# A selective-scan layer: C products in pairs in odd steps, projection pieces in even steps

## The diff under test

C groups are multiplied two in each odd step and none in an even one, and a half chunk's last group no longer falls into the first step of the half chunk after the next. All pieces of the projections start in even steps. The slots and the waits of the side jobs on TensorE, ScalarE and GpSimd are set to match.

```diff
--- before.py
+++ after.py
@@ -197,12 +197,11 @@
         BC_JOB = (12, 15)
         UT_JOB = (18, 22, 23, 26)
         BT_JOB, UNIT_JOBS = 19, 31
-        XZ_SLOT = ((0, 2), (5, 7), (10, 12), (15, 17), (20, 22), (89, 92), (100, 102), (105, 107))
-        DT_SLOT = (25, 41, 57, 73)
-        BC_SLOT, BC_SPAN = (35, 51), 4
-        DT_SPAN = 3
-        UT_SLOT = (67, 83, 86, 97)
-        BT_SLOT = 70
+        XZ_SLOT = ((0, 2), (4, 6), (8, 10), (12, 14), (16, 18), (86, 88), (98, 100), (104, 106))
+        DT_SLOT, DT_SPAN = (22, 38, 54, 70), 3
+        BC_SLOT, BC_SPAN = (32, 48), 3
+        UT_SLOT, UT_SPAN = (64, 80, 82, 94), (2, 2, 1, 1)
+        BT_SLOT = 66
         TURN_SLOT = (112, 116)
         STAT_AT = {32: 0, 34: 1, 36: 2, 38: 3}
         AGGR_AT = {40: 0, 42: 1, 44: 2, 46: 3}
@@ -221,8 +220,8 @@
                     at[XZ_SLOT[i][b]] = (base + XZ_JOB[i] + b, 1)
             for j in range(JB):
                 for b in range(CB):
-                    at[DT_SLOT[j] + 5 * b] = (base + DT_JOB[j] + b, DT_SPAN)
-                at[UT_SLOT[j]] = (base + UT_JOB[j], 1)
+                    at[DT_SLOT[j] + 4 * b] = (base + DT_JOB[j] + b, DT_SPAN)
+                at[UT_SLOT[j]] = (base + UT_JOB[j], UT_SPAN[j])
             for b in range(CB):
                 at[BC_SLOT[b]] = (base + BC_JOB[b], BC_SPAN)
             at[BT_SLOT] = (base + BT_JOB, 1)
@@ -500,7 +499,8 @@
                     for i in range(JB + 1):
                         yield
                         times_sigmoid(q, i)
-                        yield from wait_steps(4)
+                        yield from wait_steps(3)
+                    yield from wait_steps(2)
                     for j in range(JB):
                         yield from wait_steps(3)
                         if norm_next and j >= 2:
@@ -510,11 +510,11 @@
                             variance(c)
                         elif norm_next and j >= 2:
                             normalise(c, 2 * j - 3)
-                        yield from wait_steps(4)
+                        yield from wait_steps(2)
                         yield from softplus(q, j)
-                    yield
+                        yield from wait_steps(2)
                     times_sigmoid(q, JB + 1)
-                    yield from wait_steps(10)
+                    yield from wait_steps(12)
                     times_sigmoid(q, JB + 2)
                     yield from wait_steps(6)
                     times_sigmoid(q, JB + 3)
@@ -722,26 +722,22 @@
                         take_xz(q, i, 1)
                         yield
                         plus_one(q, i)
-                        yield from wait_steps(2)
+                        yield
+                    yield from wait_steps(2)
                     for j in range(JB):
                         yield from wait_steps(2)
                         take_dt(q, j, 0)
-                        yield from wait_steps(5)
+                        yield from wait_steps(4)
                         take_dt(q, j, 1)
                         if j == 0:
                             nc.scalar.preload_act_table_set("natural_log_exp_and_others")
                         logs = log_part(q, j)
-                        yield
-                        next(logs)
-                        yield
-                        next(logs)
+                        for _ in range(4):
+                            yield
+                            next(logs, None)
                         yield
                         if j >= 2:
                             take_ut(q, j - 2)
-                        yield
-                        next(logs)
-                        yield
-                        next(logs, None)
                         yield
                         if j < CB:
                             take_bc(q, j)
@@ -752,23 +748,22 @@
                         yield
                         if norm_next and j == 1:
                             root(c)
-                        yield from wait_steps(2)
+                        yield from wait_steps(3)
                     nc.scalar.preload_act_table_set("exp_and_others")
-                    take_xz(q, JB + 1, 0)
-                    yield from wait_steps(3)
-                    take_xz(q, JB + 1, 1)
-                    yield
-                    plus_one(q, JB + 1)
-                    yield from wait_steps(4)
-                    take_ut(q, 3)
-                    for i in (JB + 2, JB + 3):
-                        yield from wait_steps(3 if i == JB + 2 else 2)
+                    for i in range(JB + 1, SILUS):
                         take_xz(q, i, 0)
                         yield from wait_steps(2)
                         take_xz(q, i, 1)
                         yield
                         plus_one(q, i)
-                    yield from wait_steps(4)
+                        if i == JB + 1:
+                            yield from wait_steps(5)
+                            take_ut(q, 3)
+                            yield from wait_steps(4)
+                        elif i == JB + 2:
+                            yield from wait_steps(3)
+                        else:
+                            yield from wait_steps(5)
                     if norm_next:
                         for k in range(MB):
                             yield from modulate(c, k)
@@ -985,40 +980,38 @@
                     pe.wait_ge(win_loaded, (q + 1) * 16)
                     pe.wait_ge(freed, turn_job(q // DIRS) + MB)
                     for i in range(JB + 1):
-                        project_xz(q, i, 0)
-                        yield from wait_steps(2)
-                        project_xz(q, i, 1)
-                        yield from wait_steps(3)
+                        for b in range(CB):
+                            project_xz(q, i, b)
+                            yield from wait_steps(2)
+                    yield from wait_steps(2)
                     for j in range(JB):
                         yield from project_dt(q, j, 0)
-                        yield from wait_steps(3)
+                        yield from wait_steps(2)
                         yield from project_dt(q, j, 1)
-                        yield from wait_steps(3)
+                        yield from wait_steps(4)
                         if j < CB:
                             yield from project_bc(q, j)
                         elif j == 2:
                             turn_inputs(q, 0)
-                            yield from wait_steps(3)
+                            yield from wait_steps(2)
                             turn_b(q)
                         else:
                             turn_inputs(q, 1)
-                            yield from wait_steps(3)
+                            yield from wait_steps(2)
                             turn_inputs(q, 2)
-                        yield from wait_steps(3)
-                    project_xz(q, JB + 1, 0)
-                    yield from wait_steps(3)
-                    project_xz(q, JB + 1, 1)
-                    yield from wait_steps(5)
-                    turn_inputs(q, 3)
-                    yield from wait_steps(3)
-                    project_xz(q, JB + 2, 0)
-                    yield from wait_steps(2)
-                    project_xz(q, JB + 2, 1)
-                    yield from wait_steps(3)
-                    project_xz(q, JB + 3, 0)
-                    yield from wait_steps(2)
-                    project_xz(q, JB + 3, 1)
-                    yield from wait_steps(5)
+                        yield from wait_steps(4)
+                    for i in range(JB + 1, SILUS):
+                        project_xz(q, i, 0)
+                        yield from wait_steps(2)
+                        project_xz(q, i, 1)
+                        if i == JB + 1:
+                            yield from wait_steps(6)
+                            turn_inputs(q, 3)
+                            yield from wait_steps(4)
+                        elif i == JB + 2:
+                            yield from wait_steps(4)
+                        else:
+                            yield from wait_steps(6)
                     if q % DIRS and q + 1 < PASSES:
                         for k in range(MB):
                             turn_x(q // DIRS + 1, k)
@@ -1096,10 +1089,9 @@
                     if then:
                         for h in range(2):
                             exponent(*then, h)
-                    if k % HALF and half:
+                    if k % 2 and half:
                         add_up(half - 1, k % HALF - 1)
-                    elif half >= 2:
-                        add_up(half - 2, QG - 1)
+                        add_up(half - 1, k % HALF)
 
                 def one_pass(p, last, side):
                     for j in range(JP):
@@ -1112,7 +1104,6 @@
                         exponent(0, j, h)
                 for p in range(PASSES):
                     one_pass(p, p == PASSES - 1, unit(p + 1) if p + 1 < PASSES else wait_steps(0))
```

(1 more changed line is left out.)

## The computation

```python
xz = h @ in_w                      # 256 -> 2 * 512
xs, z = split(xz); xs = silu(xs)
proj = xs @ xproj_w                # 512 -> 512 + 64 + 64
dt = softplus(proj[..., :512] + dt_bias)
Bm, Cm = proj[..., 512:576], proj[..., 576:]
A = -exp(A_log)
def step(hst, ins):                # 256 steps in time, state 512 x 64 for each sample
    dA = exp(dt_t[:, :, None] * A)
    hst = hst * dA + (dt_t * x_t)[:, :, None] * B_t[:, None, :]
    y_t = einsum('bds,bs->bd', hst, C_t)
y = ys + xs * Dskip
return y * silu(z) @ out_w         # for both directions, then the residual and the MLP
```

## Baseline

| | |
|---|---|
| median of 3 runs | 5335.75 us (5333.31 to 5335.97) |
| profiled execution, its own time | 5332.06 us |
| its span | 5330.4 us |
| first and last scan start | 107.4 and 4874.8 us |
| VectorE busy | 4722.8 us (89%) |
| TensorE matmul busy | 4933.2 us (93%) |
| GpSimd busy | 3750.4 us (70%) |
| ScalarE busy | 3424.6 us (64%) |
| mean granted TensorE clock | 0.989 |

### Profiler output for the unedited kernel

How to read it: one execution, slowest core, us unless ns; L and a number is a source line. 1 busy time by engine, 2 the same in 40 slices (tenths; PEclk the granted TensorE clock), 3 DMA queues, 4 the chain that set the end, 5 groups by cost and what they waited for, 6 DMA issues and landing times. The chain is left out here.

```text
span 5330.4 us, 130492 instructions
## 1 busy us (share of the span) xinstructions
PE 4933.2 (93%) x44784; PEld 2525.2 (47%) x44784; DVE 4722.8 (89%) x2419; ACT 3424.6 (64%) x11498; POOL 3750.4 (70%) x6613
## 2 busy tenths in 40 slices
PE   6999999999999999999999999999999999876898
PEld 4444444444444444444445444444445444443444
DVE  2999999999999999999999999999999999996443
ACT  4776767666776767666776767666766767663112
POOL 4787868777786868777786868777786868674211
PEclk8999999999999999999999999999999999998899
DMA  3121111111121211111121211111121211113442
GB/s 106 39 64 43 61 41 53 56 38 61 40 63 43 65 38 53 56 38 61 40 63 42 65 37 54 55 38 61 42 62 38 65 37 44 36 29 106 143 157 67
DMA packets 433144, 306.75 MB, mean 58 GB/s; under 512 B 215920, under 2 KB 336240, under 8 KB 432496
## 3 DMA queue, kind: packets, MB, share of 16 engines
q1 hardware_dynamic: 428272, 294.39, 18.3%
q10 hardware_dynamic: 4224, 4.19, 0.2%
HBM read 187.27 MB, written 111.15 MB: 56 GB/s over the span
## 5 line engine op out<-in xcount | busy, mean ns | idle before, releaser
L891 DVE TENSOR_TENSOR_SCAN b_hs<-b_dA,b_u 128x1024 f32<-128x1024 f32 x2048 | 4537.7, 2269 | 242.5 <-ACT b_u L818 147.9
L1056 PE MATMUL b_ex<-b_dd,b_aw 32*128 32x512 f32 x8192 | 2651.2, 641 | 27.4 <-POOL b_dd L534 15.4
L1043 PE MATMUL b_u<-b_ud,b_bw 32*128 32x256 f32 x16384 | 2322.0, 400 | 262.3 <-DVE b_hs L891 249.5
L800 ACT ACTIVATE b_dA<-b_ex 128x496 f32<-128x496 f32 x4096 | 2291.2, 590 | 151.2 <-PE b_ex L1056 134.4
L1043 PEld LDWEIGHTS b_u<-b_ud,b_bw 32*128 32x128 f32 x16384 | 1434.8, 184 | 1121.7 <-issue 652.6
L1075 PE MATMUL b_y<-b_hs,b_cw 128*32 128x256 f32 x16384 | 1308.9, 390 | 2.3 <-DVE b_hs L891 2.3
L534 POOL TENSOR_TENSOR b_dd<-b_dr,b_mask 128x512 f32<-128x512 f32 x1024 | 1073.3, 1048 | 52.8 <-DVE b_hs L891 39.9
L543 POOL TENSOR_TENSOR b_ud<-b_ur,b_mask 128x512 f32<-128x512 f32 x1024 | 1083.5, 1058 | 0.0
L818 ACT ACTIVATE b_u<-b_hin 128x32 f32<-128x32 f32 x1792 | 365.9, 204 | 1098.6 <-PE b_u L1043 867.7
L1056 PEld LDWEIGHTS b_ex<-b_dd,b_aw 32*128 32x128 f32 x8192 | 831.7, 183 | 76.3 <-ACT b_dA L800 41.1
L570 POOL TENSOR_TENSOR b_hm<-b_first,b_hs 128x32 f32<-128x32 f32 x1792 | 479.8, 268 | 508.8 <-ACT b_first L799 487.7
(11 more groups left out here) (104 smaller groups left out, 2273.6 us busy)
## 6 DMA issues: line engine op xcount, KB each, us to landing
b_u<-scratch_ut SPq DMA_DIRECT2D x256, 128.0 KB, 2.9
scratch_y<-b_ysb SPq DMA_DIRECT2D x128, 256.0 KB, 2.3
scratch_xs<-b_xs SPq DMA_DIRECT2D x64, 256.0 KB, 2.4
scratch_sz<-b_sd SPq DMA_DIRECT2D x64, 256.0 KB, 2.2
scratch_dt<-b_sd SPq DMA_DIRECT2D x64, 256.0 KB, 2.1
scratch_ut<-b_uT SPq DMA_DIRECT2D x64, 256.0 KB, 2.4
b_ur<-scratch_ut SPq DMA_DIRECT2D x1024, 16.0 KB
b_dr<-scratch_dt SPq DMA_DIRECT2D x1024, 16.0 KB, 1.7
```

The source lines that it names most:

```text
L800: nc.scalar.activation(dA[:, j % NDA, h, :, 1:TC], src[:, :, 1:TC], ACT.Exp).then_inc(exp_done, 1)
L891: nc.vector.tensor_tensor_scan(hs[:, v, :, :, kp].rearrange("p d t -> p (d t)"), dA[:, j % NDA, :, :, :].rearrange("p h d t -> p (h d t)") ...
L1043: ins = nc.tensor.matmul(dst[:, :, tb, :], bw[row(r), c % 2, tb, :], ud[row(r), j // 2 % NPR, tb, :, :], start=(tb == 0), stop=(tb == NTB ...
L1056: nc.tensor.matmul(e[bank_of[what]][:, :], aw[row(r), p % DIRS, v, :, :].rearrange("p b s -> p (b s)"), dd[row(r), (p * PAIRS + j // 2) % ...
```

## Timing with the edit

Run time stayed within half a per cent, down by 0.16%.

The changed kernel takes 5326.06 us (median of 20 runs) beside 5333.62 us for the kernel before on the same chips: ratio 0.9984, 95% interval 0.9977 to 0.9991. The gain is real, 7.6 us, and less than a tenth of the 102 us forecast. One of the 20 runs took 5816.6 us at a mean granted clock of 0.78, where the others had 0.984 to 0.987, and the ratio leaves it out. The profiled execution spans 5323.7 us at a mean granted clock of 0.986 (0.989 before). VectorE's idle time before its scans fell from 242.5 us on the page of before to 228.8 us, while the scans' own listed time rose from 4537.7 to 4544.0 us: 13.7 us less and 6.3 us more. So there is nearly as much to win as there was.

The account below looks back on a forecast made before the run. The prediction took VectorE's scans as the bound, with only idle time before them winnable: 47 us of C waits, less 5 returning, and some 60 of the 148 and 28, so 5336 - 102 = 5234 us, range 5160 to 5315.

Parts of the forecast that it names:

- the 102 us forecast: Whole kernel: 47 us of C waits, less 5 returning elsewhere, and some 60 of the 148 and 28: 5336 to 5234 us.
- the scans set the pace: VectorE scans at 2261 ns median, 2048 one after another; a pass can't be faster; idle time before them, 223 us, is winnable.
- an even step with a piece takes 1.09 + 1.07 = 2.16 us: TensorE's even steps: injections and exponents 1.09 us plus projection piece 1.07, without a C group; fits under 2.26 us.
- an odd step takes 1.09 + 2 x 0.56 = 2.21 us: TensorE's odd steps: injections and exponents 1.09 us plus two C groups of 0.56 each; fits under 2.26 us.
- uneven steps of TensorE: Steps with C group and piece take 2.72 us, 0.45 over a scan; light steps 1.65; pushes carried input, then scan.
- ending a half's C products one step earlier: A half's eighth C group on TensorE ends one step earlier, taking away most of 47.2 us of scan waits.
- GpSimd's part: Softplus stretch: GpSimd busy 19.14 of 20 us, work unchanged; about half the idle time left to it and ScalarE's order.
- The strongest way to the slower side: Two C groups cost 0.64 us each and a fill; pairs with a piece 4.8 us against 4.52; near 5365 us; slower 0.11.

## Review

### Why the prediction was wrong

The main cause: the change frees TensorE's even steps of a C group, and that C group had been the time in which ScalarE emptied two banks of PSUM. The exponents of a step need banks that the exponents of the step before filled, because projection pieces hold the third one; ScalarE has read both 2.6 us after that step began. With the even step cut from 2.72 to 2.15 us the odd step's exponents arrive too early and wait (1.22 us from the first injection to the last exponent on average, against 0.57 free of waits), and of the 0.57 us taken out of the even step 0.36 come back in the odd one, which took 2.57 us in place of 2.21. With the pieces sent to the bank of y, which that kernel leaves unread, so that none of them holds a bank of the exponents, the changed kernel took 5212.4 us, 114 us less; with the banks held and only ScalarE's copies reading SBUF, as they do in that run, it took 5331.8 us. In the kernel before, the same freeing of the banks gave 44 us (5288.6 us). So the change is worth 76 us where banks are free and 7.6 us where they are held: the banks are shown as the main cause, with 69 us.

Point by point:

- That the scans set the pace and idle time before them is what can be won: right in kind. The size of the pace was wrong: scans are listed at 2262 ns as before, but without a wait they start 2.18 us apart (18 of them in 39.44 us with the banks free). So the bar for two steps was 4.36 us and not 4.52, and more could be won than the idle rows hold: with the banks free they fell by 69 us and the kernel by 114.
- That an even step with a piece takes 1.09 + 1.07 = 2.16 us: right, 2.15 measured.
- That an odd step takes 1.09 + 2 x 0.56 = 2.21 us: this is the step that failed. The 1.09 us for injections and exponents was read from steps behind a longer gap, and taken as a cost of TensorE's work; it holds only if two banks are empty. It was about 1.6 in the changed kernel, so the odd step took 2.57 us and the pair 4.72 us, over two scans by any reckoning. With free banks the odd step took just 2.21 us, and with an even step of 2.15 the pair is 4.36 us, exactly the pace of the scans and with nothing to spare.
- That uneven steps of TensorE explain its share of the idle time before: half right. Free banks alone gave the old schedule 44 us; the even schedule gave 76 us more on top of free banks, 1.4%, and 7.6 us with the banks held.
- That ending a half's C products one step earlier takes away most of 47.2 us: the waits went entirely, but their time reappeared as waits for the carried input, 198.8 us against 147.9.
- That GpSimd's part stays as it is: its work did, its place did not. Idle time of VectorE in which GpSimd's carried state came last rose from 1.5 to 4.5 us a pass, some 45 us over 15 passes that were booked as unchanged. With two of GpSimd's four softplus operations cut to 32 columns the changed kernel took 5283.3 us, 43 us less, so GpSimd is shown to hold that much in the changed kernel. That most of it is new with the change rests on the reckoning alone, as the kernel before was not run with the lighter work.
- That TensorE's clock plays no part was assumed without a word. In the changed kernel the clock was granted at 0.50 in eleven stretches of the scan phase, at 0.50 in one before, and by an estimate from the starts of the scans this took some 16 us of the gain (17.8 less 1.6). The separate runs of the changed kernel go the same way: the four at a mean clock of 0.984 took 5329.8 to 5332.6 us, the two at 0.987 took 5316.3 and 5317.7. It does not explain the 114 us, since with the banks free there were 19 such stretches. Why the clock fell at those steps is not shown.
- The strongest way to the slower side named a pair of 4.8 us. The length was near the measured one, for another reason: the C pair takes about 1.0 us, less than the sum, and it is the exponents ahead of it that wait. The kernel still came out ahead because the old schedule had the same bank wait in other steps: idle time fell from 1.8 to 1.1 us a pass in steps 0 to 21 and from 10.6 to 9.2 in steps 22 to 85, and rose from 3.4 to 4.1 in the rest.

The Trainium skill ("Perfetto Trace Analysis", section "Optimizing Tensor Performance", under "Matmuls") says that independent groups should rotate through PSUM banks so that their evacuation overlaps the next group's matmuls. The runs agree: with pieces out of the rotation the odd step's exponents lost 0.4 us of their delay on average (1.22 to 0.81) and the kernel 114 us. The same page of the Trainium skill (section "Optimization Strategy") says that one gap repeated over a stretch, on the engine that should be saturated, can mean too little SBUF or PSUM for the next tile. The runs agree: the 0.26 us before every second scan was such a gap, and it went when the third bank was free.

Neither half of the change works alone: the new slots with one C group in each step took 5423.9 us, the old slots with C groups in pairs 5415.4 us. Whether GpSimd's lateness and the bank wait add up fully was not tried; with the banks free ScalarE waited 410.0 us for GpSimd's carried state between 500 and 4300 us, beside 251.2 in the changed kernel and 196.9 before, so its part is larger there.

### What to carry to other kernels

A stage time read from a trace includes the spacing in which it ran, and the pace of an engine is the distance from start to start where it does not wait, which can be less than the listed duration (2.18 against 2.26 us here). Before a schedule is tightened, follow each operation that fills a shared bank back to the read that frees it, and compare that loop (here 2.6 us from a step's start) with the new distance between steps. Moving filler work out of a step can take away exactly the time that another engine needed; and two levelling changes can be worth 8 us together while each alone costs more than 80.

### What the runs showed of the hardware

Scans of 128x1024 float32 on VectorE are listed at 2.26 us each but start 2.18 us apart when none of them waits: 18 took 39.44 us together. A scan that starts after a wait is listed at 2.29.

TensorE's granted clock fell to 0.50 for 3.4 to 6.8 us at a time in the middle of a busy phase. At that level 16 column-tiled matmuls of 256 columns were listed at 1.94 us, against 1.07 at full clock, and each stretch set the scans back by 1.3 to 2.8 us (an estimate from their starts).

At full clock two C groups back to back, these 16 matmuls, hold TensorE for 1.01 us until the next injection starts (2614.74 to 2615.75), while one group of 8 held it for 0.56: little was saved by joining them. The eight injection and four exponent matmuls of a step, on different row tiles, ran together in 1.08 us, though the page lists one injection at 401 ns and one exponent matmul at 643 ns on average. One exponent started half a microsecond after the other where its bank was still being read, while the injections went on.

ScalarE's copies from a still tile of SBUF instead of PSUM made less than 0.2% of difference to the kernel (5331.8 against 5326.1 us), though single ones took longer: 434 against 412 ns for the copies of 256 columns into b_sd.
